# Turning expert tokens in 32x32 blocks on VectorE, by way of DRAM, instead of on TensorE

## The edit

TensorE no longer turns tokens. VectorE transposes each group in 32x32 blocks within SBUF (two instructions), SyncE writes the result to a DRAM buffer, and four DMAs bring it back so that each block lies in its place. ScalarE and VectorE then make the high and low halves from SBUF instead of PSUM. The block transposes of group n + 2 stand in step n, right after the output of the group before is taken; the store and placement follow. Loads and gathers run four groups ahead. The two PSUM banks of the turn become one, for the two transposes of the chosen tokens, which move two groups earlier. At a stage's start, groups 0 and 1 are turned and placed before any product.

```diff
+        blocks_t = sb("blocks_t", [P, TH * D])
+        lined = sb("lined", [P, NB, KD, P])
...
-        t_bank = [bank(f"t{n}") for n in range(2)]
+        choice_bank = bank("choice")
...
+        def by_block(k):
+            return lined[:, :, k, :].rearrange("p b (t c) -> p b t c", c=SQ)
+
+        def split_of(xt, p, k):
+            return xt[:, p, k, :].rearrange("p (t b c) -> p b t c", b=NB, c=SQ)
...
+            def store_blocks(n):
+                if not (isinstance(n, int) and n == 0):
+                    sp.wait_ge(blocks_placed, 16 * NB * n)
+                    sp.sem_inc(passed, 1)
+                sp.wait_ge(blocks_turned, n + 1)
+                sp.sem_inc(passed, 1)
+                sp.dma_start(blocks_out[:, :], blocks_t[:, :]).then_inc(blocks_stored, 16)
+
+            def place_blocks(n):
+                sp.wait_ge(blocks_stored, 16 * (n + 1))
+                sp.sem_inc(passed, 1)
+                if not (isinstance(n, int) and n == 0):
+                    for k in range(KD):
+                        sp.wait_ge(turned[k], n)
+                        sp.sem_inc(passed, 1)
+                w = KD * P
+                for a in range(NB):
+                    sp.dma_start(lined[a * SQ:(a + 1) * SQ, :, :, :].rearrange("r b k q -> r b (k q)"),
+                                 blocks_out.rearrange("(b r) (a x) -> a r b x", r=SQ, x=w)[a])\
+                        .then_inc(blocks_placed, 16)
+
+            def ahead(n, p, b, load=True, store_last=True, residual=True):
+                if store_last:
+                    store(n - 1, 1 - p)
+                store_blocks(n + 2)
+                if load:
+                    load_tok(n + 4, p)
+                if store_last:
+                    wait_stored(1 - p, b - 1 + p)
+                if residual:
+                    load_res(n + 1, 1 - p)
+                place_blocks(n + 2)
+
             load_tok(0, 0)
             weights(sg_t, su_t, sd_t)
+            load_tok(1, 1)
             sp.dma_start(start[:, :], batch_start).then_inc(const_loaded, 16)
             load_res(0, 0)
-            load_tok(1, 1)
             load_res(1, 1)
+            store_blocks(0)
+            load_tok(2, 0)
+            place_blocks(0)
+            store_blocks(1)
+            load_tok(3, 1)
+            place_blocks(1)
             expert(0)
...
             def token_high(n, p):
+                act.wait_ge(blocks_placed, 16 * NB * (n + 1))
                 for k in range(KD):
-                    act.wait_ge(turn_full[k], n + 1)
-                    act.activation(xt_high[:, p, k, :], t_bank[k][:, :], ACT.Copy).then_inc(xt_high_done, 1)
+                    act.activation(split_of(xt_high, p, k), by_block(k), ACT.Copy).then_inc(xt_high_done, 1)
...
-            def turn(n, p, loaded, value):
-                pe.wait_ge(loaded[p], value)
-                for k in range(KD):
-                    pe.wait_ge(turned[k], n)
-                    for t in range(TH):
-                        ins = pe.transpose(t_bank[k][:, t * P:(t + 1) * P], tok[:, p, t, k * P:(k + 1) * P],
-                                           ident[:, :])
-                    ins.then_inc(turn_full[k], 1)
...
+            def turn_blocks(n, p, loaded, value):
+                dve.wait_ge(loaded[p], value)
+                if not (isinstance(n, int) and n == 0):
+                    dve.wait_ge(blocks_stored, 16 * n)
+                for k in range(KD):
+                    ins = dve.transpose(blocks_t[:, :].rearrange("p (a k t c) -> p k t a c", a=NB, k=KD, c=SQ)[:, k],
+                                        tok[:, p, :, k * P:(k + 1) * P].rearrange("p t (a r) -> p t a r", r=SQ))
+                ins.then_inc(blocks_turned, 1)
...
                 hidden(n, 0)
                 if finish is not None:
                     finish[0](n - 1, 1 - p, finish[1])
+                if rows is not None:
+                    turn_blocks(n + 2, p, *rows)
                 if rounds:
                     largest(rounds[0])
```

More of the change, by code:

```diff
@@ L29 @@
 EPS = 1e-5
+SQ = 32
+NB = P // SQ
 class Ring:
@@ L151, in __init__ @@
         self.share_done = sem("share_done")
-        self.scores_done = sem("scores_done")
         self.tag = tag
@@ L484, in dve_scores @@
                           self.expd[:, :, :],
-                          self.share[:, :].unsqueeze(2).to_broadcast([P, T, E]), ALU.mult)\
-            .then_inc(self.scores_done, 1)
+                          self.share[:, :].unsqueeze(2).to_broadcast([P, T, E]), ALU.mult)
 R = 64
@@ L923, in experts @@
 def experts(nc, tag, sem, x_in, xn_in, wg_t, wu_t, wd_t, sg_t, su_t, sd_t, acc, ident, scores, batch_start,
-            from_pool, const_loaded, consts, entry=None):
+            blocks_out, from_pool, const_loaded, consts, entry=None):
     with ExitStack() as ctx:
@@ L978, in experts @@
         add_set = [sem(f"add_set{n}") for n in range(2)]
-        turn_full = [sem(f"turn_full{n}") for n in range(KD)]
+        blocks_turned, blocks_stored, blocks_placed = sem("blocks_turned"), sem("blocks_stored"), sem("blocks_placed")
         turned = [sem(f"turned{n}") for n in range(KD)]
@@ L1037, in load_res, with store @@
                 sp.dma_start(res[:, p, :, :], group(x_rows, n)).then_inc(res_loaded[p], 16)
-            def store(n, p, b):
+            def store(n, p):
                 for c in range(2):
@@ L1043, in store, with wait_stored @@
                 sp.dma_start(group(acc_rows, n), res[:, p, :, :]).then_inc(stored[p], 16)
+            def wait_stored(p, b):
                 sp.wait_ge(stored[p], 16 * (b + 1))
@@ L1057, in _ @@
             sp.dma_start(start[:, :], batch_start).then_inc(const_loaded, 16)
             load_res(0, 0)
-            load_tok(1, 1)
             load_res(1, 1)
+            store_blocks(0)
[4 more added lines that the diff above has]
+            place_blocks(1)
             expert(0)
-            with sp.Fori(1, B) as b:
+            ahead(0, 0, 0, store_last=False, residual=False)
+            ahead(1, 1, 0)
+            with sp.Fori(1, B - 2) as b:
@@ L1063, in _ @@
                 for p in range(2):
-                    for k in range(KD):
[L1065 to L1071, removed]
-            expert(1)
-            for p in range(2):
-                store(GROUPS - 2 + p, p, B - 1)
@@ L1075, in _, with routed_ahead @@
-            with sp.Fori(2, E) as e:
-                expert(e)
+                    ahead(2 * b + p, p, b)
+            expert(1)
+            ahead(GROUPS - 4, 0, B - 2, load=False)
+            ahead(GROUPS - 3, 1, B - 2, load=False)
+            ahead(GROUPS - 2, 0, B - 1, load=False)
+            ahead(GROUPS - 1, 1, B - 1, load=False, residual=False)
+            ahead(GROUPS, 0, B, load=False, residual=False)
+            wait_stored(0, B - 1)
+            def routed_ahead(e, ps=(0, 1)):
+                for p in ps:
+                    store_blocks(GROUPS + 2 * e + p + 2)
+                    place_blocks(GROUPS + 2 * e + p + 2)
@@ L1077, in _ @@
+            routed_ahead(0, (1,))
+            expert(2)
+            with sp.Fori(1, E - 2) as e:
+                routed_ahead(e)
+                expert(e + 2)
             if entry is not None:
                 entry.sp_weights(sp)
+            routed_ahead(E - 2)
+            if entry is not None:
                 sp.wait_ge(entry.first_scattered, 16)
@@ L1100, in gather @@
             def gather(n, e, p):
-                for k in range(KD):
-                    pool.wait_ge(turn_full[k], n - 1)
+                pool.wait_ge(blocks_turned, n - 1)
                 pool.sem_inc(passed, 1)
@@ L1122, in _ @@
             gather(GROUPS + 1, 0, 1)
+            gather(GROUPS + 2, 1, 0)
+            gather(GROUPS + 3, 1, 1)
             def step(q, j, prepare):
                 n, e, p = GROUPS + 4 * q + j, 2 * q + j // 2, j % 2
[L1126 to L1130, removed]
+                if prepare:
+                    gather(n + 4, e + 2, p)
+                if (prepare or j < 2) and p == 0:
+                    for piece in range(PIECES // 2):
+                        piece_low(pool, e + 2, j // 2, piece)
                 if entry is None or not isinstance(q, int) or j < 2:
@@ L1244, in output, with step @@
                     ins.then_inc(o_full[c], 1)
-            def step(n, p, slot, before, after, choice=False):
+            def step(n, p, slot, before):
                 for k in range(KD):
@@ L1252, in step, with shared @@
                     output(n - 1, 1 - p, before)
[L1253 to L1265, removed]
+                for f in range(1, FB):
+                    hidden(n, p, slot, f)
+            def shared(b, p, first=False):
+                step(2 * b + p, p, 0, None if first else 0)
             pe.wait_ge(w_low_done, 2 * KD)
@@ L1273, in _, with routed @@
                     shared(b, p)
-            for p in range(2):
-                shared(B - 2, p)
-            pe.wait_ge(turned[0], GROUPS - 1)
             pe.wait_ge(at_ready, 1)
```

(43 more changed lines are left out.)

## The computation

```python
logits = jnp.einsum('bsd,ed->bse', hidden_states, gate_w)
scores = jax.nn.softmax(logits, axis=-1).transpose(0, 2, 1)
topk_w, topk_idx = jax.lax.top_k(scores, cap)                  # cap = 128
x_tok = jnp.take_along_axis(hidden_states[:, None, :, :], topk_idx[..., None], axis=2)
g = jnp.einsum('becd,efd->becf', x_tok, Wg)
u = jnp.einsum('becd,efd->becf', x_tok, Wu)
h = jax.nn.gelu(g, approximate=False) * u
eo = jnp.einsum('becf,edf->becd', h, Wd) * topk_w[..., None]
flat = flat.at[flat_idx].add(eo.reshape(-1, d))
...
gs = jnp.einsum('bsd,fd->bsf', hidden_states, Ws_g)
us = jnp.einsum('bsd,fd->bsf', hidden_states, Ws_u)
shared = jnp.einsum('bsf,df->bsd', jax.nn.gelu(gs, approximate=False) * us, Ws_d)
return out + shared
```

## Baseline

| | before |
|---|---|
| median of 3 runs | 3324.56 us |
| time of the profiled execution | 3323.26 us |
| its span | 3321.3 us |
| TensorE busy | 3097.1 us (93%) |
| VectorE busy | 2110.5 us (64%) |
| ScalarE busy | 1376.8 us (41%) |
| GpSimd busy | 1126.8 us (34%) |
| DMA traffic | 309.00 MB, mean 93 GB/s |

### One profiled run, no edit

One profiled execution on the slowest core, in us unless ns is written; L12 is line 12 of the kernel. 1 busy time (PEld: TensorE's weight loads), 2 busy tenths in 40 slices (PEclk: granted clock), 3 DMA queues, 4 the chain that ended last, 5 costly groups with the idle time before them and its releaser, 6 DMA issues. The chain is left out here.

```text
span 3321.3 us, 52699 instructions
## 1 busy us (share of the span) xinstructions
PE 3097.1 (93%) x17808; PEld 2475.7 (75%) x17808; DVE 2110.5 (64%) x3650; ACT 1376.8 (41%) x2540; POOL 1126.8 (34%) x1050
## 2 busy tenths in 40 slices
PE   7999989999999998899898898988979999999997
PEld 6778768888888887555555555555558888888886
DVE  5776657745555555878768787687747745555553
ACT  2434333334344333536445364464623334434432
POOL 1212110015777776220302303123010015767765
PEclk9999989999999999999999999999979999999999
DMA  2211132233454453314324243241332234454453
GB/s 64 76 63 38 51 115 84 87 114 88 96 114 99 96 119 74 105 59 132 88 89 126 63 133 92 79 138 58 121 114 94 84 108 90 96 118 96 96 117 45
DMA packets 246935, 309.00 MB, mean 93 GB/s; under 512 B 21056, under 2 KB 204864, under 8 KB 246848
## 3 DMA queue, kind: packets, MB, share of 16 engines
q1 hardware_dynamic: 197696, 240.72, 22.9%
q0 software_dynamic: 49152, 67.14, 11.8%
HBM read 173.57 MB, written 117.44 MB: 88 GB/s over the span
## 5 line engine op out<-in xcount | busy, mean ns | idle before, releaser
L1161 ACT ACTIVATE f_act_out<-f_bank_g 128x512 f32<-128x512 f32 x384 | 229.4, 597 | 905.6 <-PE f_bank_g L94 905.5
L1316 DVE TENSOR_TENSOR f_h<-f_bank_u,f_act_out 128x512 f32<-128x512 f32 x384 | 265.3, 691 | 381.1 <-ACT f_act_out L1161 176.4
L94 PE MATMUL f_bank_o<-f_w_high,f_h_high 128*128 128x256 f32 x1536 | 433.0, 282 | 5.9 <-DVE f_h_low L1321 5.9
L94 PE MATMUL f_bank_o<-f_w_low,f_h_high 128*128 128x256 f32 x1536 | 432.1, 281 | 0.0
L94 PE MATMUL f_bank_o<-f_w_high,f_h_low 128*128 128x256 f32 x1536 | 432.1, 281 | 0.0
L94 PE MATMUL f_bank_g<-f_xt_high,f_w_high 128*128 128x512 f32 x768 | 312.1, 406 | 14.2 <-DVE f_w_low L1012 10.9
L2145 DVE TENSOR_REDUCE b_row_shift<-b_bank_s 128x1 f32<-128x1024 f32 x256 | 310.5, 1213 | 22.9 <-PE b_bank_s L1981 21.5
L1862 ACT ACTIVATE b_prob<-b_bank_s,b_row_shift 128x1024 f32<-128x1024 f32 x256 | 284.5, 1111 | 74.5 <-DVE b_row_shift L2145 74.3
L94 PE MATMUL f_bank_g<-f_xt_high,f_w_low 128*128 128x512 f32 x768 | 301.0, 392 | 0.0
L94 PE MATMUL f_bank_g<-f_xt_low,f_w_high 128*128 128x512 f32 x768 | 300.5, 391 | 0.0
L1110 POOL DMA_INDIRECT f_tok<-xn,f_take_from x256 | 261.3, 1021 | 115.3 <-issue 59.8
(11 more groups left out here) (242 smaller groups left out, 6703.5 us busy)
## 6 DMA issues: line engine op xcount, KB each, us to landing
prob_blocks<-b_blocks_t SPq DMA_DIRECT2D x64, 512.0 KB, 2.6
f_tok<-xn SPq DMA_DIRECT2D x32, 512.0 KB, 4.5
f_raw<-in_L_ffn_Wg SPq DMA_DIRECT2D x32, 512.0 KB, 4.3
f_raw<-in_L_ffn_Wu SPq DMA_DIRECT2D x32, 512.0 KB, 5.5
f_raw<-in_L_ffn_Wd SPq DMA_DIRECT2D x32, 512.0 KB, 7.6
b_prob_t<-prob_blocks SPq DMA_DIRECT2D x128, 128.0 KB, 2.9
a_x<-in_x SPq DMA_DIRECT2D x8, 1024.0 KB, 5.6
x<-a_x SPq DMA_DIRECT2D x8, 1024.0 KB, 4.5
```

The lines of the kernel that those rows point to most:

```text
L94: ins = pe.matmul(out, a(k), b(k), start=(first and n == 0), stop=(last and n == total - 1))
L1161: act.activation(act_out[:, f % 2, :], g_bank[f % 2][:, :], ACT.Gelu).then_inc(gelu_done[f % 2], 1)
L1316: dve.tensor_tensor(h[:, f % 2, :], u_bank[f % 2][:, :], act_out[:, f % 2, :], ALU.mult)\
```

## A guess before measuring

The prediction took TensorE as the bound in the expert groups: 84 us saved on turns, less 26 us for selection steps and 28 us for later stage starts, gave -30 us, 3294 us, stated as 3292 us, range 3262 to 3318.

## On the chip

Run time stayed within half a per cent, down by 0.31%.

The change made the kernel a little faster. Over 16 runs of each the median went from 3322.74 us (3314.81 to 3325.52) to 3312.81 us (3302.92 to 3321.75). The ratio is 0.9969, with a 95% interval of 0.996 to 0.9979: about 10 us less, where 3292 us and a gain of some 32 us had been forecast. The profiled execution took 3302.92 us, the fastest of the 16, so single differences between the two traces say more than sums over the whole span.

The account below looks back on a forecast made before the run.

Parts of the forecast that it names:

- What was gained: Expert groups, TensorE's path: removing the turn of about 0.88 us in each of 96 groups is worth 84 us.
- The late start: Start of each expert stage: the first product comes 14 us later, costing 28 us for two stages.
- The selection steps: 11 steps per layer: VectorE's chain is at its limit, so they gain nothing and lose 0.3 us; 26 us off the saving.
- Waits for DMA: Later groups: blocks placed about a step ahead, extra 1 MB per 16.5 us fits beside DMA share 0.50; no waits counted.
- -84 + 26 + 28: Whole kernel: turn saving less selection steps and late starts, summing to -30 us, 3294 us; chance of faster 0.81.

## Review

### Why the prediction was half right

**What was gained.** Step: the turn costs 0.88 us in each of 96 groups, 84 us in all. This held. With half the transposes left out of the kernel before, the kernel took 0.9888 of its time, 37 us less, and in the changed kernel a plain routed group went from 17.43 to 16.53 us.

**The late start.** Step: each expert stage starts 14 us later, 28 us for two. This held. In the first stage the first product moved from 464.91 to 479.91 us, 15 us; in the second, counted from the attention stage's last product, it came 14.5 us later. With the store and placing of the first group issued ahead of other loads, the wait before the first product fell from 22.4 to 18.2 us. The kernel took 0.9947 of the time before, against 0.9969, but the intervals touch and the traces show the gain given back in the first steps.

**The selection steps.** Step: in 22 steps VectorE's chain is at its limit, so they gain nothing and lose 0.3 us, 26 us off the saving. VectorE's last low halves do end TensorE's wait there, but the term was too large and the added block transposes, which it charged with the loss, cost next to nothing. From the first to the twelfth output product a stage went from 192.3 and 191.6 us to 190.4 and 190.0 us: the steps gained 0.16 us each instead of losing 0.3 us, so the term is 11 x 2 x 0.88 less 3.5, about 16 us. With half of the block transposes left out of these steps the kernel took 0.9906 of the time before, and 0.9902 with all of them (both with a wait on GpSimd that is told below). The kernel before with half of TensorE's transposes left out has no block transposes of tokens and took 189.9 and 190.4 us over the same steps, about as much as the changed kernel, and there too the output product begins at once behind the last low half. As the trace reads, the limit is VectorE's unbroken work behind the product of quarter 1 of the hidden values: 8.4 us with the selection in it, beside 8.3 us of TensorE for three quarters (36 products at 0.23 us); the turn used to give it 0.88 us of room. No run shortened that stretch.

**Waits for DMA.** Step: the extra traffic brings no waits in the later groups. This held: the DMA share rose from 0.50 to 0.69, and in the routed stretch all of TensorE's waits were for the weights' low parts. At a change of expert that wait rose from 0.26 to 0.5 us: VectorE's share of the work ends 14.1 us after the output product's start instead of 14.8 us, 0.7 us earlier, but TensorE comes 0.9 us earlier. What holds VectorE there no run tells. From the 18th to the 44th output product a stage went from 460.3 to 440.5 us, where 26 times 0.88 us would be 22.9 us; that is 3 us short, and some 7 us for both stages in full. The forecast had no term for it.

**The step that failed** is the sum itself, "-84 + 26 + 28": it takes GpSimd's work to be without a price, and so lacks what the change does to GpSimd's place in time. Gathers run four groups ahead instead of two, so in a stage's first expert group and in its last pair of experts GpSimd makes its three weight subtractions at another time than before, just when VectorE makes the last low halves of a group. In the changed kernel such a low half took 3.5 us and 5.5 us in the second stage instead of 0.68 us (3.5 and 4.8 us in the first). TensorE stood for 2.15 and 4.18 us, and after the second stop its granted clock had a mean of 0.71 for 5 us. With one wait more, that lets GpSimd begin only behind the low halves, both stops vanished and the kernel took 3290.6 us, 0.9902 of the time before (0.9885 to 0.9918). So the collision was worth 22 us by the timed runs (17 us by the traces of the two places). That the kernel without it stands where the forecast put it (3292 us) is in part luck: the forecast charged 26 us for the selection steps, which cost 16 us, and nothing for the changes of expert, which cost 7 us. With the subtractions moved ahead of the gather in every expert, 24 of 28 experts collide and the kernel took 3413.6 us, in one run. In the other four the subtractions begin 0.8 us later, behind the last low half, and TensorE does not stop.

The Trainium skill's page "SBUF — State Buffer", section "Who interferes with whom", states that a VectorE instruction with two SBUF inputs contends with a GpSimd instruction that reads SBUF, since both use one shared read interface, that this is an exclusive lock, and that the order of issue decides who blocks. On who contends the trace agrees: among VectorE's operations under GpSimd's subtractions the low halves (two SBUF inputs) went up to 5.54 us, while the products with one input in PSUM stayed at 0.69 us and the block transposes, with one SBUF input, at about 0.70 us. On the order it does not in every case: GpSimd's record begins first, by 0.08 to 0.8 us, in three of the four collisions, but in that of 5.54 us VectorE's begins 0.67 us before it. The same rule, read against the diff, names what had to be looked for: each place where GpSimd's arithmetic changes its time.

**The main cause of the measured outcome**, 10 us less, is therefore this: TensorE lost 84 us of transposes on its critical path (37 us measured for half of them), and about 74 us came back: 29 us from the late start of two stages, 16 us in the selection steps, 7 us at the changes of expert, and 22 us, by the run that removes it, from GpSimd's subtractions shutting VectorE's low halves out. Only the transposes and this last item were priced by runs of their own; the other three are read off the traces. The items come from different traces and runs, so the sum is good to some microseconds only. The attention stage between the expert stages, which the change does not touch, was about 7 us shorter in the profiled execution of the changed kernel than in that of the kernel before (from the last output product of the first expert stage to VectorE's copy of the scores in the second, less the 3.3 us by which that copy now stands behind the first block transposes); three of the short falls of the granted clock that the trace of before has there, at 1589, 1630 and 1729 us, are missing from it. The changed kernel with the wait on GpSimd has all three again (at 1575, 1616 and 1715 us). So the 7 us are most of what made that execution the fastest of 16, and they are not counted as a gain of the change.

### What to carry to other kernels

When work is moved off the busiest engine, write down for each helper engine what its order is before and after, in the first and last rounds of the loop too, and look where its arithmetic on SBUF now meets VectorE's operations with two SBUF inputs. A wait on the neighbour's counter can be cheap against what it saves: here GpSimd waited 0.3 and 2.5 us per stage, and the kernel gained 22 us for the four places. And where a second engine is just in time, removing work from the first one gains only up to that engine's chain: find the point at which the chain is pinned to the first engine before you blame what was added, since work put ahead of that point costs little while it fits into the wait there (1.3 us of block transposes in front of a wait of 0.97 us).

### What the runs showed of the hardware

- A blocked VectorE operation did not get in between GpSimd's back-to-back subtractions: it was held over all that was left of three of them, and ended about 0.56 us after the last one in each of the four collisions (3.52 to 5.54 us instead of 0.68 us). The collision did not lengthen GpSimd's work: its three subtractions took 3.77 us in two collisions and 3.78 us free of them. They took 4.3 us in the two others, but also 4.35 to 4.39 us in four places without any long low half (in the kernel with the subtractions ahead of the gather); in all of these their record begins while GpSimd's issue of a scatter is still running.
- VectorE's block transpose of 128x512 fp32 within SBUF took 0.67 to 0.71 us and was not stretched beside GpSimd's subtractions in 52 meetings.
- The trip of 512 KB to DRAM and back in rearranged order took 2.7 us for the store and 3.7 us for each of the four placing transfers (medians from issue to landing), beside gathers, scatters and weights at a DMA share of 0.69, and once the stage was running no wait of TensorE of 0.2 us or more was for placed tokens.
